# Expert rows: scattered ahead of the experts, or stored by token and gathered tile by tile

## What was changed

Normalised rows go to `x2_rows`, ordered by token, by one plain DMA per group. Each row now carries 258 floats instead of 260, since the token number is no longer part of it. Which token stands in which expert slot is kept as a table of 128 lanes by 264 columns (33 columns for each expert), summed up in PSUM: for every tile and choice GpSimd builds a one-hot of the lane (128x128, fp16), VectorE a one-hot of the column scaled by the token's number (128x264, fp16), and TensorE multiplies them. VectorE turns the sum into token numbers. Each expert tile then gathers its 384 rows by three indirect DMAs on GpSimd from `x2_rows`, one tile ahead; the writing of `out` is taken two tiles late in GpSimd's order. The 64 scatters into `expert_in`, the zeroing of the regions' ends and SyncE's loads of the tiles are gone.

```diff
-            def scatter(q, b):
-                pool.wait_ge(placed, q + 1)
-                pool.wait_ge(xg_ready, q * QT + QT)
-                pool.wait_ge(extras_ready, q + 1)
+            def lanes_of(q):
+                pool.wait_ge(placed, q + 1)
+                if q:
+                    pool.wait_ge(in_list, q)
                 for c in range(2):
                     for u in range(QT):
-                        pool.indirect_dma_start(expert_in, bass.IndirectOffsetOnAxis(ap=pos[:, b, c, u:u + 1], axis=0),
-                                                xg[:, b, u, :], None, bounds_check=E * REGION - 1, oob_is_err=False).then_inc(scattered[b], 16)
+                        pool.tensor_scalar(in_lane[:, c * QT + u], lane_h[:], lane_f[:, c, u:u + 1], None, ALU.is_equal).then_inc(lanes_ready, 1)
...
+            def ahead(m, column):
+
+                if not isinstance(m, int):
+                    wait_alone(pool, acc_ready, m * (TS * 16))
+                    wait_alone(pool, xin_loaded, m * (TS * 16))
+                pool.tensor_copy(tok_now[:], tok_next[:]).then_inc(tok_step, 1)
+                wait_alone(pool, tok_step, m * 3 + 1)
+                pool.tensor_copy(tok_next[:], tok_x[:]).then_inc(tok_step, 1)
+                wait_alone(pool, tok_step, m * 3 + 2)
+                pool.tensor_copy(tok_x[:], list_u[:, bass.ds(column, TS)]).then_inc(tok_step, 1)
+                wait_alone(pool, tok_step, m * 3 + 3)
+                wait_alone(pool, x_ps, m + 1)
+                wait_alone(pool, marks_ready, m + 1)
+                wait_alone(pool, less_ready, m + 1)
+                for q in range(TS):
+                    pool.indirect_dma_start(x_in[:, q, :], None, x2_rows, bass.IndirectOffsetOnAxis(ap=tok_x[:, q:q + 1], axis=0),
+                                            bounds_check=N - 1, oob_is_err=False).then_inc(xin_loaded, 16)
+
+            def add_rows(m):
+
+                for q in range(TS):
+                    wait_alone(pool, y_ready, m * TS + q + 1)
+                    pool.indirect_dma_start(out, bass.IndirectOffsetOnAxis(ap=tok_now[:, q:q + 1], axis=0), y_out[:, q, :], None,
+                                            bounds_check=N - 1, oob_is_err=False).then_inc(y_scattered, 16)
+                wait_alone(pool, y_scattered, m * (TS * 16) + TS * 16)
+                pool.sem_inc(y_free, 1)
...
+            def step(m, column):
+                ahead(m, column)
+                add_rows(m)
+                rows_to_add(m)
...
@@ route on VectorE
+                then(dve.tensor_copy(col_f[:], col_n[:]))
+                for c in range(2):
+                    for u in range(QT):
+                        dve.tensor_scalar(in_col[:, c * QT + u], col_h[:], col_f[:, c, u:u + 1], tok_val[:, q * QT + u:q * QT + u + 1],
+                                          ALU.is_equal, ALU.mult).then_inc(cols_ready, 1)
...
@@ on TensorE
+            def into_list(q):
+                for i in range(2 * QT):
+                    if i % 4 == 0:
+                        pe.wait_ge(lanes_ready, q * (2 * QT) + i + 4)
+                        pe.wait_ge(cols_ready, q * (2 * QT) + i + 4)
+                    last = pe.matmul(psO, in_lane[:, i], in_col[:, i], start=(q == 0 and i == 0), stop=False)
+                last.then_inc(in_list, 1)
```

More of the change, by code:

```diff
@@ L67 @@
 THIRD = -(-(1 << THIRD_B) // TS)
-REGION = N + T + P
-PAD = T + P
+COLS = -(-N // P) + 1
+COLS = -(-COLS // TS) * TS
+REGION = COLS * P
+LIST = E * COLS
+WRAP = 4097.0
 HIDE = 1e6
@@ L73 @@
 PACK_B = 7
-TOK, FIRST, LESS = C, C + 1, C + 2
-CX = C + 4
+FIRST, LESS = C, C + 1
+CX = C + 2
 def attention_and_experts(nc, x, adj, Wq, Wk, Wv, Wr, W1, b1, W2, b2, out):
@@ L106, in attention_and_experts @@
         same_e = sb("same_e", [P, E, QT], F32)
-        pad_row = sb("pad_row", [P, 1, CX], F32)
+        tok_val = sb("tok_val", [P, NT], F32)
+        lane_h = sb("lane_h", [P, P], F16)
+        col_i = sb("col_i", [P, LIST], I32)
+        col_h = sb("col_h", [P, LIST], F16)
+        listed_f = sb("listed_f", [P, LIST], F32)
+        list_u = col_i[:].bitcast(U32)
+        tok_x = sb("tok_x", [P, TS], U32)
         tok_i = sb("tok_i", [P, NT], I32)
@@ L142, in attention_and_experts @@
         posq = sb("posq", [P, 2, QT], F32, sums)
-        pos = sb("pos", [P, 2, 2, QT], U32, sums)
+        pos_n = sb("pos_n", [P, 2, QT], I32, sums)
+        col_n = sb("col_n", [P, 2, QT], I32, sums)
+        col_f = sb("col_f", [P, 2, QT], F32, sums)
+        lane_f = sb("lane_f", [P, 2, QT], F32, sums)
         hide = sb("hide", [P, NT], F32, sums)
@@ L160, in attention_and_experts @@
         posq_p = sb("posq_p", [P, 2, 1], F32, sums)
-        pos_p = sb("pos_p", [P, 2, 1], U32, sums)
+        pos_np = sb("pos_np", [P, 2], I32, sums)
+        col_np = sb("col_np", [P, 2], I32, sums)
+        col_fp = sb("col_fp", [P, 2], F32, sums)
+        lane_fp = sb("lane_fp", [P, 2], F32, sums)
+        val_p = sb("val_p", [P, 3], F32, sums)
         z_flat = z_all[:].rearrange("p t c -> p (t c)")
@@ L235, in attention_and_experts @@
         att.close()
-        first_rows = (z_flat[:, 5120:5120 + C], z_flat[:, 5120 + C:5120 + C + CX])
+        z_half = z_flat.bitcast(F16)
+        in_lane = z_half[:, 0:2 * QT * P].rearrange("p (i s) -> p i s", s=P)
+        in_col = z_half[:, 2 * QT * P:2 * QT * (P + LIST)].rearrange("p (i s) -> p i s", s=LIST)
+        Z1 = QT * (P + LIST)
+        Z2 = Z1 + E * C
+        first_rows = (z_flat[:, Z2:Z2 + C], z_flat[:, Z2 + C:Z2 + C + CX])
         more_rows_out = (xt[:], prod[:].rearrange("p k c -> p (k c)")[:, 0:CX])
@@ L356, in attention_and_experts @@
         PER_ROUND = -(-(1 << ROUND_B) // KR)
-        ROUTEP = 21
+        ROUTEP = 23
         def which(j):
@@ L412, in load_weights, with keep_x2 @@
                 sp.dma_start(matrices[m][1][:], matrices[m][0][bass.ds(e, 1)].rearrange("a (k p) h -> p (a k) h", p=P)).then_inc(w_raw[m], 16)
-            sp.sem_inc(xg_free, 2)
+            def keep_x2(q, b):
+                sp.wait_ge(xg_ready, q * QT + QT)
+                sp.wait_ge(extras_ready, q + 1)
+                sp.dma_start(x2_rows.rearrange("(t p) c -> p t c", p=P)[:, q * QT:(q + 1) * QT, :], xg[:, b]).then_inc(x2_kept[b], 16)
             store_x2(0)
             store_x2(1)
[L416 to L419, removed]
+            for q in range(NT // QT):
+                keep_x2(q, q % 2)
+                if q < 2:
+                    store_x2(2 + q)
             sp.wait_ge(norm_ready, NT // QT)
             sp.dma_start(b2_rows.rearrange("p e c -> p (e c)"), b2.rearrange("(a e) c -> a (e c)", a=1).to_broadcast([P, E * C])).then_inc(b2_loaded, 16)
[L423 to L434, removed]
             sp.wait_ge(attention_done, 1)
@@ L438, in _ @@
             load_weights(0, 1)
[L440 to L478, removed]
+            with sp.Fori(1, E) as e:
+                load_weights(e, 0)
+                load_weights(e, 1)
         @block.gpsimd
@@ L491, in _ @@
             pool.memset(ones[:], 1.0).then_inc(zeroed, 1)
[L492 to L496, removed]
+            pool.memset(nbr[:, 0:GT * K - 3 * CC], 0.0).then_inc(zeroed, 1)
+            pool.iota(iota_i[:, 0, :], pattern=[[1, E]], base=0, channel_multiplier=0).then_inc(counted, 1)
+            pool.iota(iota_i[:, 1, :], pattern=[[REGION, E]], base=0, channel_multiplier=0).then_inc(counted, 1)
+            pool.iota(col_i[:], pattern=[[1, LIST]], base=0, channel_multiplier=0).then_inc(counted, 1)
+            pool.iota(tok_i[:], pattern=[[P, NT]], base=0, channel_multiplier=1).then_inc(counted, 1)
+            pool.iota(tile_n[:], pattern=[[1, NT]], base=0, channel_multiplier=0).then_inc(counted, 1)
             pool.wait_ge(zeroed, 2)
             pool.affine_select(out=tri[:], in_=ones[:], compare_op=ALU.is_gt, fill=0.0, base=0,
-                               pattern=[[1, P]], channel_multiplier=-1).then_inc(route_consts, 1)
+                               pattern=[[1, P]], channel_multiplier=-1).then_inc(counted, 1)
             pool.wait_ge(xn_stored, 80)
-            pool.wait_ge(nbr_zeroed, 1)
+            pool.wait_ge(zeroed, 3)
             pool.wait_ge(w_t, 2)
@@ L543, in scatter_packed @@
                 for c in range(2):
-                    pool.indirect_dma_start(expert_in, bass.IndirectOffsetOnAxis(ap=pos_p[:, c, :], axis=0),
-                                            rows[1], None, bounds_check=E * REGION - 1, oob_is_err=False).then_inc(done, 16)
+                    pool.tensor_scalar(in_lane[:, c], lane_h[:], lane_fp[:, c:c + 1], None, ALU.is_equal).then_inc(lanesp[i], 1)
+                pool.indirect_dma_start(x2_rows, bass.IndirectOffsetOnAxis(ap=tok_p[:, i:i + 1], axis=0),
+                                        rows[1], None, bounds_check=N - 1, oob_is_err=False).then_inc(done, 16)
                 pool.indirect_dma_start(out, bass.IndirectOffsetOnAxis(ap=tok_p[:, i:i + 1], axis=0),
```

(156 more changed lines are left out.)

140 lines of the change are left out of this document (50 added, 90 removed).

## What the kernel has to compute

```python
x = x + gnn(layernorm(x), adj, Wq, Wk, Wv)
xn = layernorm(x)
probs = softmax(xn @ W_router)                      # 8 experts
topk_p, topk_i = top_k(probs, 2); topk_p /= topk_p.sum(-1, keepdims=True)
combine = (one_hot(topk_i, 8) * topk_p[..., None]).sum(1)
for e in range(8):
    y = relu(xn @ W1[e] + b1[e]) @ W2[e] + b2[e]
    out = out + combine[:, e:e + 1] * y
x = x + out
```

## Where the time went without the edit

| what | value |
|---|---|
| median of 3 executions | 836.38 us (835.64 to 836.41) |
| the profiled execution | 835.4 us |
| its span | 833.6 us |
| busy: PE / DVE / ACT / POOL | 82% / 66% / 50% / 50% |
| PE busy in 310 to 330, 330 to 350, 350 to 370 us | 3.97, 11.16, 10.85 us |
| PE busy in 500 to 600 us | 99.85 us |
| first matmul of the first expert tile | at 416.81 us |

### Its profile

How to read it: one execution, slowest core, us unless ns; L and a number is a source line. 1 busy time by engine, 2 the same in 40 slices (tenths; PEclk the granted TensorE clock), 3 DMA queues, 4 the chain that set the end, 5 groups by cost and what they waited for, 6 DMA issues and landing times.

```text
span 833.6 us, 19659 instructions
## 1 busy us (share of the span) xinstructions
PE 683.7 (82%) x5772; PEld 623.9 (75%) x5773; DVE 548.1 (66%) x1868; ACT 415.7 (50%) x1052; POOL 419.6 (50%) x452
## 2 busy tenths in 40 slices
PE   2449999999997933372199999999999999999994
PEld 1438888888886622372199999999999999999994
DVE  8837666566785698613557675777777677675553
ACT  2626566566565422431346555456565555554551
POOL 2077777777771087777213344335443443434334
PEclk9999999999999665556589999999999999999997
DMA  9893355335131013268734133251342333122211
GB/s 290 263 239 95 95 144 142 94 84 137 37 93 62 1 70 118 81 202 278 262 90 146 55 116 114 64 177 59 114 131 106 120 128 110 62 60 73 69 57 48
DMA packets 90084, 97.67 MB, mean 117 GB/s; under 512 B 10027, under 2 KB 79029, under 8 KB 89900
## 3 DMA queue, kind: packets, MB, share of 16 engines
q1 hardware_dynamic: 71548, 62.39, 24.8%
q0 software_dynamic: 18480, 34.66, 13.4%
HBM read 81.85 MB, written 31.13 MB: 136 GB/s over the span
## 4 chain that ended last, share of the span: by engine, by line
PE 74%; issue 7%; POOL 6%; DVE 5%; ACT 4%; DMA 3%; SPq 1%; POOLq 0%; DVEq 0%; ACTq 0%
PE psE L1454 15%; PE psY L1256 9%; PE psH L1443 8%; PE psH L1444 8%; PE psH L1445 8%; PE psE L1456 8%; PE psQ L1266 4%; PE psQ L1245 4%; POOL expert_in L536 4%; PE codes L1219 3%; PE psT L1228 3%; PE psH L1427 2%; POOL nbr L519 1%; PE psL L1356 1%; ACT xT L1534 1%
## 5 line engine op out<-in xcount | busy, mean ns | idle before, releaser
L508 POOL DMA_INDIRECT nbr<-xn_rows,idx x160 | 164.6, 1029 | 83.7 <-issue 80.4
L1454 PE MATMUL psE<-w_parts,h_hi 128*128 128x512 f32 x552 | 201.8, 399 | 0.0
L1672 ACT ACTIVATE z_all<-psH,b1T 128x384 f32<-128x384 f32 x192 | 112.1, 584 | 166.7 <-PE psH L1445 166.7
L1159 DVE TENSOR_TENSOR h_lo<-z_all,h_hi 128x384 fp32r<-128x384 f32 x192 | 106.6, 558 | 101.1 <-ACT h_hi L1673 96.8
L1456 PE MATMUL psE<-w_parts,h_lo 128*128 128x256 f32 x552 | 154.0, 279 | 0.0
L592 POOL DMA_INDIRECT out<-y_out,tok_now x72 | 74.3, 1032 | 123.7 <-DVE y_out L1135 107.6
L1443 PE MATMUL psH<-x_hi,w_hi 128*128 128x384 f32 (+1 forms) x384 | 127.6, 332 | 3.0 <-DVE x_lo L1114 2.2
L1444 PE MATMUL psH<-x_lo,w_hi 128*128 128x384 f32 (+1 forms) x384 | 127.6, 332 | 0.0
L1445 PE MATMUL psH<-x_hi,w_lo 128*128 128x384 f32 (+1 forms) x384 | 127.2, 331 | 0.0
L1454 PEld LDWEIGHTS psE<-w_parts,h_hi 128*128 128x128 f32 x552 | 103.6, 188 | 18.7
L1673 ACT ACTIVATE h_hi<-psH,b1T 128x384 fp32r<-128x384 f32 x192 | 110.8, 577 | 0.0
(11 more groups left out here) (333 smaller groups left out, 1098.4 us busy)
## 6 DMA issues: line engine op xcount, KB each, us to landing
w_raw<-in_L_ffn_W SPq DMA_DIRECT2D x16, 1024.0 KB, 5.7
x_in<-expert_in SPq DMA_DIRECT2D x25, 390.0 KB, 3.6
adj_even<-in_adj SPq DMA_DIRECT2D x4, 2048.0 KB
late<-in_adj SPq DMA_DIRECT2D x4, 2048.0 KB
expert_in<-pad_row SPq DMA_DIRECT2D x8, 520.0 KB, 6.9
x_all<-in_x SPq DMA_DIRECT2D x4, 1024.0 KB, 9.3
xn_rows<-z_all SPq DMA_DIRECT2D x4, 1024.0 KB
out<-x_all SPq DMA_DIRECT2D x4, 1024.0 KB
```

The costliest lines, as they stand in the source:

```text
L508: pool.indirect_dma_start(nbr[:, u * K + k, :], None, xn_rows, bass.IndirectOffsetOnAxis(ap=idx[:, u, k:k + 1], axis=0), bounds_check=ROW0 ...
L1159: dve.tensor_tensor(h_lo[:, hc, :], h_f[:, hc, :], h_hi[:, hc, :].bitcast(F32), ALU.subtract).then_inc(hl_ready, 1)
L1454: pe.matmul(psE[:, q, :], h_hi[:, hc, m], w2_parts[:, b, hc].rearrange("p s c -> p (s c)"), start=(hc == 0), stop=False)
L1672: act.activation(h_f[:, hc, :], psH[:, hc % RING, 0:T], ACT.Relu, bias=b1T[:, e * HC + hc:e * HC + hc + 1])
```

## Timing with the edit

Run time went up by 8.7%.

The changed kernel takes 909.03 us (median of four executions), the kernel before 836.09 us (four executions). The ratio is 1.087, 95% interval 1.085 to 1.089, without one execution of the changed kernel that took 3210 us and that no trace here explains. The prediction was 868 us with a range of 826 to 898: the direction is right, the time lies outside the range.

A forecast was written before the change was run, and what follows sets the result against it. The prediction took GpSimd's serial 19 us step, against TensorE's 17.2 us tile, to bound the expert stage. About 30 us there and 2 us in sorting, on top of 836, gave 868 us, range 826 to 898.

The forecast's parts named there:

- The direction and the mechanism: Expert stage: GpSimd's serial step exceeds TensorE's tile, VectorE waits for gathered sums, TensorE for VectorE; slower by over 0.2%, chance 0.72.
- The length of the step: Expert stage, GpSimd per tile: indirect DMAs 12 us, scatters' landing 2, landing of gathered sums 3.2, copies 2; 19 us.
- the discount: Expert stage: 43 us more lowered to about 30, since landings are long only beside weight loads.
- its own sum: Expert stage: GpSimd's 19 us a tile against TensorE's 17.2, over 24 tiles, 43 us more.
- the tile that the step was compared with: Expert stage: TensorE taken as full, 395 us over 23 tiles, 17.2 us a tile.
- The sorting stage: Stage before the experts: from 10 us less to 8 us more, likeliest 2 more.
- wait given back: Sorting stage: VectorE's 19.7 us wait for the last group's logits shrinks to about 11, giving back 9 us.
- VectorE's column one-hots: Sorting stage: 64 one-hots at 0.17 us, 3.3 us a group with small steps, 13 us in all, nearly all on VectorE's chain.
- this exchange: End of the sorting stage: the last scatters and their landing go; the list, three token copies and three gathers replace them.
- the strongest way to the other side: Whole kernel: GpSimd keeps just inside TensorE's tile and the sorting stage gives back 12 us; 824 us.
- The 16-bit operation that the estimate leaned on: Sorting stage, VectorE: eight operations of 512 columns took 1.9 us, giving an estimate of 0.17 us for 264 columns.

## Afterwards

### Why the prediction missed the size

The main cause of the slowdown: GpSimd's work for one expert tile, a single chain of three row gathers, three scatters, their landing, three gathers of sums and their landing, grew longer than TensorE's tile. GpSimd was busy 164 us of the expert stage before and 258 us after; its step is 19.4 us, where a full tile of TensorE needs 17.4. Two things made the chain longer, and either one taken back gives most of the time back. The first is the three row gathers. The second is a wait: the kernel before waited for its scatters ahead of the next gathers of sums only from one expert to the next (7 times, 10.8 us), the changed kernel in every tile (66.9 us). With this wait put behind the gathers again within each expert, all DMAs kept, the kernel took 864.75 us instead of 909.03. With two of the three row gathers left out and the wait kept it took 855.3 us. With all three row gathers kept at a quarter of their bytes it took 912.0 us, so the bytes of the rows are not it.

The difference of the two profiled spans, 72.9 us, adds up by the starts of the tiles: 12.8 us until the first tile, 57.3 from there over 24 tiles, 2.8 behind them.

**The direction and the mechanism** (GpSimd's serial step exceeds TensorE's tile, VectorE waits for the sums, TensorE for VectorE): right in kind, with one more wait than forecast. VectorE did wait for the sums, 21.6 us in all, but TensorE waited twice as long, 43.5 us, for the normalised rows themselves, which GpSimd can only start to fetch when its step has come round.

**The length of the step**, forecast at 19 us, came out at 19.4. That this is so close is in part luck, as its terms came out otherwise: the scatters' landing took 66.9 us over 23 waits, 2.9 us where 2 were taken; the landing of the gathers of sums 46.2 over 24, 1.9 us where 3.2 were taken from the kernel before; the copies with their waits and the pause before the first row gather 2.6 us where 2 were taken.

**The step that failed in the expert stage is the discount.** The prediction had 43 us from its own sum and took 30, because landings are long only beside the loads of weights. The observation is right: in the kernel before, the wait for the gathers of sums was 4.2 to 5.3 us in the 11 tiles where a weight load of 1 MB had been issued shortly before, and 1.3 to 2.7 us in the other 13. But the 3.2 us in the sum already were the average over both kinds, so they were discounted twice. In the changed kernel that landing did shorten, and the scatters' landing became the long one: it took 4.8 to 5.5 us in four tiles, each time with a weight load issued among the three scatters. The prediction took 30 us for this stage, and it came to 60.1.

The rest of the gap to 60 is the tile that the step was compared with. The prediction took 17.2 us, from 395 us over 23 tiles; by the starts of the tiles 23 of them took 386.0 us, 16.8 each, since full tiles take 17.39 and three short ones about 13.2. All 24 together took 16.9 each, and 19.4 less 16.9 over 24 tiles is the 60 us. GpSimd's step does not get shorter on the short ones (it is never under 17.8 us). Nor does a chain without slack make up for a long landing: four times the starts of two tiles were 25.3 to 26.1 us apart, at these four landings, with the next weight load beside the row gathers that followed.

**The sorting stage** was forecast at 2 us more and took 12.8. It splits at two points: where VectorE begins with the extra "packed" tile, and where the first expert tile begins to be fetched.

- Up to VectorE's start on the packed tile the changed kernel is 12.6 us later (389.98 against 377.41 us). The prediction had 4 here: 13 us of new work on VectorE less 9 us of wait given back. The wait was sized rightly (it fell by 8.5 us to 11.16). **The mis-sized term is VectorE's column one-hots**: 0.17 us each forecast, from 16-bit operations of 512 columns, and 3.3 us a group. Sixteen took 4.7 us, 0.29 each, about 5.3 a group with the small steps, 21 us for the four groups. Built for the first group alone, they let the experts start 7.2 us earlier. The forecast had no term for GpSimd's lane one-hots. In the last group these end 4.5 us after VectorE's, at 394.56 us, and TensorE adds up the list behind them before it scores the packed tile.
- From there to the start of the first tile's fetch the changed kernel needs 24.0 us where the kernel before needed 32.3, with its last scatters in that stretch. From that start to the first expert matmul it needs 15.7 us where the kernel before needed 7.1: three token copies and three gathers (the last issued at 421.1 us) in place of one plain load. The two nearly cancel. The prediction had put this exchange at 2 us less in all, without a row for it. With one gather in place of three the experts started 5.8 us earlier.

**The range** ended at 898 us. Its top was the sum of the forecast terms with 11 us added (836, 43 and 8 us are 887), though a chain without slack passes on every delay. Its lower end, 826 us, left out the 824 us that the prediction itself gave as the strongest way to the other side.

The Trainium skill, "DMA: Bandwidth & Descriptors", section "SWDGE vs HWDGE vs iDMA", says that for DMAs issued from GpSimd a program on one of its cores works out the descriptors. The traces fit that: an indirect gather holds GpSimd for 1114 ns with 1032-byte rows and for 1131 with 256-byte ones, 128 rows each time, so between these two the price is by DMA and not by byte.

### What to carry to other kernels

When one engine both fetches and writes back by indirect DMA, add up its whole step, landings included, and compare it with the full tile of the engine that sets the pace. Here GpSimd had 4.6 us to spare in a tile, and three gathers with the pauses before them (5.2 us) and a landing of 2.9 us took more than that. Being 2 us over then costs those 2 us in every tile and each long landing on top. When a loop is reordered, look at where its waits have gone: one wait that had stood behind other work, and now stood ahead of it, was worth 44 us here, beside the new gathers. Put it back before counting DMAs.

A transfer done by plain DMA from another engine's queue, overlapped with everything, is not made cheaper by being turned into a gather on the engine that is the next to be full, even if it removes 64 scatters elsewhere. Those had kept GpSimd busy for 68 us, but without them VectorE's wait for the last group was only 8.5 us shorter, and the stretch from the packed tile to the first tile's fetch 8.3.

The Trainium skill, "DMA: Bandwidth & Descriptors", under "Two DMAs through the same engine are not ordered", says that only a waited completion semaphore orders one DMA behind another. That is why the chain holds landings at all: here 2.9 us a tile for the scatters, which can be taken off the chain between two tiles of one expert, as their tokens are distinct.

### What was not expected of the hardware

- A comparison of 128x128 fp16 elements against one scalar for each lane took GpSimd 0.58 us in the last two groups (16 in 9.25 us) and 0.70 to 0.73 in the first two. VectorE did 128x264 with two operations in 0.29 us beside it.
- The 16-bit operation that the estimate leaned on, 512 columns in 0.24 us, was no measure for 264 columns with two scalars from memory, 0.29 us. Whether the second scalar, the length, or GpSimd at work at the same time makes the difference was not tested.
- TensorE's granted clock was 0.98 in the expert stage before, 0.95 after, and 0.97 with the wait moved. Its busy time went from 405.2 to 418.7 us with the same 2400 matmuls, and 411.6 with the wait moved. With 46.6 us more of idle time these 13.5 us make up the 60.1 us. How much of them would have gone at the full clock was not tested; where TensorE waits for GpSimd's rows anyway, a faster tile would only have waited longer.
